# A two-layer CIN tower: blocks in pairs, wide GpSimd sums, two alternating VectorE chains, ScalarE 13 quads ahead

**Profile.** One profiled execution on the slowest core, in us unless ns is written; L12 is line 12 of the kernel. 1 busy time (PEld: TensorE's weight loads), 2 busy tenths in 40 slices (PEclk: granted clock), 3 DMA queues, 4 the chain that ended last, 5 costly groups with the idle time before them and its releaser, 6 DMA issues.

```text
span 964.3 us, 15480 instructions
## 1 busy us (share of the span) xinstructions
PE 884.2 (92%) x3452; PEld 635.7 (66%) x3452; DVE 795.0 (82%) x2259; ACT 639.5 (66%) x2167; POOL 851.1 (88%) x770
## 2 busy tenths in 40 slices
PE   0048999999999999999999999999999999999998
PEld 0016676677777666777766666677777777777773
DVE  3025889988988999888989898899999999999982
ACT  2015676777767667777676677777777777777772
POOL 6755999999999999999999999998888889888890
PEclk9988999999999999999999999999999999999999
DMA  7032221112221111112221111202221111110000
GB/s 189 13 107 78 104 77 57 38 52 79 90 96 56 60 56 56 50 44 77 93 98 51 58 59 52 63 29 83 85 95 65 59 57 60 56 50 1 1 0 1
DMA packets 26527, 60.14 MB, mean 62 GB/s; under 512 B 4568, under 2 KB 11960, under 8 KB 22489
## 3 DMA queue, kind: packets, MB, share of 16 engines
q1 hardware_dynamic: 22361, 57.27, 17.7%
q0 software_dynamic: 4096, 2.11, 1.7%
HBM read 55.17 MB, written 4.20 MB: 62 GB/s over the span
## 4 chain that ended last, share of the span: by engine, by line
POOL 33%; PE 30%; issue 26%; DVE 5%; DMA 3%; ACT 2%; POOLq 0%; SPq 0%; DVEq 0%; ACTq 0%
POOL part L248 22%; POOL emb L235 10%; PE ps L686 4%; PE vec_sums L696 4%; DVE chain L575 4%; PE act_sums L698 4%; PE act_sums L697 4%; PE act_sums L696 4%; PE vec_sums L697 4%; PE vec_sums L698 4%; DMA x_shift<-x_rows 2%; ACT scaled L422 2%; DVE z L509 1%; PE vec_sums L789 1%; POOL cur L265 1%
## 5 line engine op out<-in xcount | busy, mean ns | idle before, releaser
L422 ACT ACTIVATE scaled<-act_sums,xs 128x128 f32<-128x128 f32 x2048 | 584.2, 368 | 254.2 <-PE act_sums L698 238.7
L575 DVE SCALAR_TENSOR_TENSOR chain<-vec_sums,xs,chain 128x128 f32<-128x128 f32 x1536 | 420.6, 341 | 0.0
L248 POOL TENSOR_TENSOR part<-part,scaled 128x512 f32<-128x512 f32 x256 | 329.2, 1286 | 1.7 <-ACT scaled L422 1.0
L696 PE MATMUL vec_sums<-w_lo,cur_hi 128*128 128x512 f32 x512 | 239.0, 467 | 6.4 <-DVE chain L575 2.9
L248 POOL TENSOR_TENSOR part<-scaled 128x512 f32<-128x512 f32 x128 | 168.7, 1318 | 58.9 <-ACT scaled L422 37.4
L575 DVE SCALAR_TENSOR_TENSOR chain<-vec_sums,xs,part 128x128 f32<-128x128 f32 x512 | 144.1, 344 | 85.2 <-POOL part L248 54.5
L696 PE MATMUL act_sums<-w_lo,cur_hi 128*128 128x512 f32 x512 | 201.8, 394 | 1.5 <-DVE cur_lo L537 1.5
L697 PE MATMUL vec_sums<-w_hi,cur_hi 128*128 128x512 f32 x512 | 200.5, 392 | 0.0
L698 PE MATMUL vec_sums<-w_hi,cur_lo 128*128 128x512 f32 x512 | 200.5, 392 | 0.0
L698 PE MATMUL act_sums<-w_hi,cur_lo 128*128 128x512 f32 x512 | 200.4, 391 | 0.0
L697 PE MATMUL act_sums<-w_hi,cur_hi 128*128 128x512 f32 x512 | 200.1, 391 | 0.0
(11 more groups left out here) (71 smaller groups left out, 334.2 us busy)
## 6 DMA issues: line engine op xcount, KB each, us to landing
x_shift<-x_rows SPq DMA_DIRECT2D x31, 1024.0 KB
x_four<-x_rows SPq DMA_DIRECT2D x31, 256.0 KB
x_shift<-x_rows SPq DMA_DIRECT2D x31, 256.0 KB
x_rows<-xt SPq DMA_DIRECT2D x16, 256.0 KB, 2.5
emb<-tbl,ids_sb POOLq DMA_INDIRECT x128, 5.2
w_raw<-w SPq DMA_DIRECT2D x4, 512.0 KB, 6.4
wt<-W_top SPq DMA_DIRECT2D x2, 512.0 KB, 6.1
picks_sb<-picks SPq DMA_DIRECT2D x1, 384.0 KB, 4.2
```

Of the source, the lines that this page charges most:

```text
L248: nc.gpsimd.tensor_tensor(part[:, sb], scaled[:, sb, 0] if n == 0 else part[:, sb], scaled[:, sb, n + 1], ALU.add).then_inc(part_added, 1)
L422: last = nc.scalar.activation(scaled[:, e % 2, n, i, :], act_sums[:, bank, i * MAPS:(i + 1) * MAPS], ACT.Copy, scale=xs[:, sc, QUAD * n + ...
L575: last = nc.vector.scalar_tensor_tensor(out=chain[:, sb, i, :], in0=vec_sums[:, bank, i * MAPS:(i + 1) * MAPS], scalar=xs[:, sc, QUAD * (S ...
L696: nc.tensor.matmul(bank, hi, w1_lo[:, maps], start=True, stop=False)
```

**Starting point.**

| | before |
|---|---|
| time, median of 3 runs | 969.51 us (966.81 to 973.98) |
| time of the profiled execution | 966.14 us |
| its span | 964.3 us |
| mean granted TensorE clock | 0.991 |
| PE busy | 884.2 us (92%) |
| POOL (GpSimd) busy | 851.1 us (88%) |
| DVE (VectorE) busy | 795.0 us (82%) |
| ACT (ScalarE) busy | 639.5 us (66%) |
| chain that ended last | POOL 33%, PE 30%, issue 26%, DVE 5% |

**Reference program.**

```python
e = jnp.stack([tbl_f[ids[:, f]] for f in range(32)], axis=1)      # (512, 32, 32)
# CIN, x0 = prev = e; filter_0 (1, 32*32, 128), filter_1 (1, 32*128, 128)
for W in (filter_0, filter_1):
    z = jnp.einsum('bhd,bmd->bhmd', x0, prev).reshape(b, h * m, d)
    cur = jax.nn.relu(jnp.einsum('bpd,pn->bnd', z, W[0]))
    prev = cur
    outs.append(cur)
z = jnp.sum(jnp.concatenate(outs, axis=1), axis=-1)               # (512, 256)
h = jnp.concatenate([z, dense_ctx], axis=1)
h = jnp.maximum(h @ W_top1 + b_top1, 0.0)
h = jnp.maximum(h @ W_top2 + b_top2, 0.0)
y = h @ W_top3
```

**Modification.** The four blocks of a strip are taken in two pairs. ScalarE's scaled quads of a pair lie side by side, so that a GpSimd sum is 1024 wide; GpSimd sums the four quads and then also the four lanes, down to one 128-wide `part` for each block. VectorE adds its products straight onto it in `cur1`, one chain for each block of the pair, alternating; the folds behind are gone. ScalarE's quads run 13 ahead of VectorE's in place of four. Layer 0 runs two strips ahead, `cur0` and `xs` have three buffers. The factor common to the layer-0 products is copied to PSUM by ScalarE (a new copy of 128x512 each strip), and the product is in three pieces. The loads of a strip are 12 DMAs of 32 partitions in place of three, issued up to two strips ahead. `w1_raw` shares memory with `scaled`. All loops are unrolled.

```diff
-QUADS = FIELDS // QUAD
-SCALED = 4
-SUMMED = QUADS - SCALED
+HALF = 8
+SLOTS = 16
+LEAD = 13
 ACT_BANKS = 2
 VEC_BANKS = 4
-PIECES = 2
+PIECES = 3
 W1_PARTS = 4
 EARLY = 48
-TURN_STEPS = (5, 6)
-TURN_BLOCK = 2
-GATHERS = 4
+GATHERS = 2
+POOL_STEPS = 5
+STTS = HALF * QUAD
+CUR = 3
+TILE_SLOTS = (7, 8, 10, 11)
+FAR_SLOT = 13
+TURN_SLOT = 3
+FAR_HIGH_SLOT = 7
+XS_SLOT = 1
...
+        scaled = sb("scaled", [P, 2, QUAD, 2, QUAD * MAPS])
+        part = sb("part", [P, 2, 2, MAPS])
...
+        w1_raw = scaled[:, 1].rearrange("p q b n -> p (q b n)")
...
+        def place(unit):
+
+            pair, r = divmod(unit, HALF)
+            return pair // 2, 2 * (pair % 2) + r % 2, r // 2
...
+            def add_pair(p):
+                halves = scaled[:, p % 2]
+                total = halves[:, 0]
+                for n in range(1, QUAD):
+                    pool.wait_ge(act_scaled, HALF * p + 2 * n + 2)
+                    if n > 1:
+                        pool.wait_ge(part_added, POOL_STEPS * p + n - 1)
+                    nc.gpsimd.tensor_tensor(total, total, halves[:, n], ALU.add).then_inc(part_added, 1)
+                four = total.rearrange("p b (h n) -> p b h n", n=MAPS)
+                pool.wait_ge(part_added, POOL_STEPS * p + 3)
+                nc.gpsimd.tensor_tensor(total[:, :, 0:2 * MAPS], total[:, :, 0:2 * MAPS],
+                                        total[:, :, 2 * MAPS:4 * MAPS], ALU.add).then_inc(part_added, 1)
+                pool.wait_ge(part_added, POOL_STEPS * p + 4)
+                if p >= 2:
+                    pool.wait_ge(chained, STTS * (p - 2) + 2)
+                nc.gpsimd.tensor_tensor(part[:, p % 2], four[:, :, 0], four[:, :, 1],
+                                        ALU.add).then_inc(part_added, 1)
 
...
+            for p in range(PAIRS):
+                for n in range(done, min(done + GATHERS, total)):
+                    gather(n)
...
+            def load_shift(a):
+                t, s = a // PER_TILE, a % 2
                 sp.wait_ge(x_stored[s], (t + 1) * 2 * DMA)
-                first = x_rows[bass.ds(a, 1), 0:1, :].rearrange("o f c -> (o f) c")
-
-                sp.dma_start(x_four[:, s], bass.AP(first.tensor, first.offset,
-                                                   [[0, SHIFTS // ST], [COLS, FIELDS], [1, COLS]]),
-                             ).then_inc(shift_in[s], DMA)
-                sp.dma_start(x_shift[:, s, FAR], bass.AP(first.tensor, first.offset + SHIFTS * COLS,
-                                                         [[0, SHIFTS // ST], [COLS, FIELDS], [1, COLS]]),
-                             ).then_inc(shift_in[s], DMA)
-
-                sp.dma_start(x_shift[:, s, 1:].rearrange("p t c -> p (t c)"),
-                             bass.AP(first.tensor, first.offset,
-                                     [[ST * COLS, SHIFTS // ST], [COLS, FIELDS], [1, ST * COLS]]),
-                             ).then_inc(shift_in[s], DMA)
-
-            def step(a, s, tile=None):
-
-                if isinstance(a, int) and a == STRIPS - 1:
-                    return
-
-                sp.wait_ge(z_ready, PIECES * a)
-                load_shift(a + 1, (a + 1) // PER_TILE if isinstance(a, int) else tile, 1 - s)
-                turn = turned_in(a)
-                if turn is not None:
-                    store_x(turn)
+                if a >= 2:
+                    sp.wait_ge(z_ready, PIECES * (a - 1))
+                at = x_rows[a, 0:1, :]
+                for sq in range(SHIFTS // ST):
+                    rows = slice(sq * FIELDS, (sq + 1) * FIELDS)
+                    sp.dma_start(x_four[rows, s], bass.AP(at.tensor, at.offset, [[COLS, FIELDS], [1, COLS]]),
+                                 ).then_inc(four_in[s], DMA)
+                    sp.dma_start(x_shift[rows, s, 1:].rearrange("p t c -> p (t c)"),
+                                 bass.AP(at.tensor, at.offset + ST * sq * COLS,
+                                         [[COLS, FIELDS], [1, ST * COLS]]),
+                                 ).then_inc(shift_in[s], DMA)
+                for sq in range(SHIFTS // ST):
+                    rows = slice(sq * FIELDS, (sq + 1) * FIELDS)
+                    sp.dma_start(x_shift[rows, s, FAR],
+                                 bass.AP(at.tensor, at.offset + SHIFTS * COLS, [[COLS, FIELDS], [1, COLS]]),
+                                 ).then_inc(shift_in[s], DMA)
...
+            def copy_four(a):
+                s = a % 2
+                act.wait_ge(four_in[s], (a + 1) // 2 * FOUR_DMAS * DMA)
+                act.wait_ge(z_ready, PIECES * a)
+                nc.scalar.copy(ps_four[:], x_four[:, s]).then_inc(four_ready, 1)
+
...
+            def step(a):
                 turn = turned_in(a)
+                for slot in range(SLOTS):
+                    j = SLOTS * a + slot + LEAD
+                    if 0 <= j < UNITS:
+                        scale_quad(j)
+                    if slot == XS_SLOT and a + 1 < STRIPS:
+                        take_xs(a + 1)
+                    if slot == TURN_SLOT and turn is not None:
                         copy_x(turn)
+                    if slot == FAR_HIGH_SLOT and a + 2 < STRIPS:
+                        far_high(a + 2)
+                    if a == -1 and slot == FIRST_FOUR_SLOT:
+                        copy_four(1)
+                    if slot == FOUR_SLOT and a + 3 < STRIPS:
+                        copy_four(a + 3)
+                    if slot == FAR_SLOT and a + 2 < STRIPS:
+                        take_cur0(a + 2)
...
+            def product(a, piece):
+
+                s = a % 2
                 if piece == 0:
+                    dve.wait_ge(shift_in[s], (a + 1) // 2 * SHIFT_DMAS * DMA)
+                    dve.wait_ge(four_ready, a)
                     dve.wait_ge(l0_done, a)
                     dve.wait_ge(far_ready, a)
...
+            def chain_quads(g):
+
                 for i in range(QUAD):
+                    for blk in range(2):
+                        unit = 2 * g + blk
+                        c, e, q = place(unit)
+                        p = unit // HALF
+                        if i == 0:
+                            dve.wait_ge(vec_sums_ready, unit + 1)
+                        first = q == 0 and i == 0
+                        nth = 2 * QUAD * g + 2 * i + blk
+                        if first and blk == 0:
+                            dve.wait_ge(part_added, POOL_STEPS * (p + 1))
+                            if c == 0:
+                                dve.wait_ge(xs_ready, 1)
+                        if not first:
+                            dve.wait_ge(chained, nth - 1)
+                        nc.vector.scalar_tensor_tensor(
+                            out=cur1[:, c % 2, e, :],
+                            in0=vec_sums[:, unit % VEC_BANKS, i * MAPS:(i + 1) * MAPS],
+                            scalar=xs[:, c % CUR, QUAD * (QUAD + q) + i, e:e + 1],
+                            in1=part[:, p % 2, blk, :] if first else cur1[:, c % 2, e, :],
+                            op0=ALU.mult, op1=ALU.add).then_inc(chained, 1)
+
+            def step(a):
+                if a >= 1:
+                    dve.wait_ge(xs_ready, a + 1)
+                for m in range(HALF):
+                    if a >= 0:
+                        chain_quads(HALF * a + m)
+                    if a + 2 < STRIPS:
+                        if m < PIECES:
+                            product(a + 2, m)
+                        if m == 4:
+                            far_low(a + 2)
+                        if m == 6:
+                            take_cur0(a + 2)
+                            add(acc0, acc0_done, a + 2, ps0[:])
+                    if m == 5 and a >= 1:
+                        add1(a - 1)
...
+            def quad_for_act(j):
+                c, e, q = place(j)
+                if j % (2 * HALF) == 0:
+                    pe.wait_ge(cur0_lo_ready, c + 1)
+                if j >= ACT_BANKS:
+                    pe.wait_ge(act_scaled, j - ACT_BANKS + 1)
+                quad(act_sums[:, j % ACT_BANKS, :], c, e, q).then_inc(act_sums_ready, 1)
+
+            def quad_for_vec(i):
+                c, e, q = place(i)
+                if i >= VEC_BANKS:
+                    g, blk = divmod(i - VEC_BANKS, 2)
+                    pe.wait_ge(chained, 2 * QUAD * g + 2 * (QUAD - 1) + blk + 1)
+                quad(vec_sums[:, i % VEC_BANKS, :], c, e, QUAD + q).then_inc(vec_sums_ready, 1)
 
             def top_early(m):
 
                 cols = slice(m * P, (m + 1) * P)
                 nc.tensor.matmul(ps_h1[m], wt1_ctx[:, cols], ctx_sb[:], start=True, stop=False)
                 nc.tensor.matmul(ps_h1[m], wt1[:, 0, cols], pooled[:, 0, :], start=False, stop=False)
 
+            def step(a):
                 turn = turned_in(a)
+                for slot in range(SLOTS):
+                    unit = SLOTS * a + slot
+                    if unit >= 0:
+                        quad_for_vec(unit)
```

(186 more changed lines are left out.)

179 lines of the change are left out of this document (21 added, 158 removed).

**Effect.** The edit saved 5.3% of the run time.

The changed kernel takes 917.6 us (median of 4 runs, 917.03 to 918.58) against 968.16 us: ratio 0.947, 95% interval 0.9445 to 0.9501. Its profiled span is 916.8 us against 964.3 us, at a granted clock of 0.994.

What follows compares the result with a forecast made beforehand. GpSimd was taken to bound the kernel while gathering, TensorE nearly so after. Gains of 35 us in the strips, 7 at the start and 3 at the end made 45: 969.5 - 45 = 924 us, range 902 to 952.

Steps and rivals of the forecast that it cites:

- GpSimd's time per strip: While gathers are issued, GpSimd bounds the strips at 27.5 us (own work 27.2); without folds it needs 23 us.
- TensorE's floor: TensorE nearly bounds strips after the gathers: 26.4 us a strip against 25.7 us of matmuls, untouched by the change.
- A term sized too small: the strips: All 30 strips come near TensorE's floor, from 27.05 us on average to 25.9, giving back 35 us.
- pile-ups on VectorE: Small stalls in the strips where VectorE's products, the low part and the sums pile up, leaving strips at 25.9 us.
- The feared rival: VectorE's alternating add chains can't issue back to back: 27.8 us a strip, 990 us; slower by over 1% given 0.07.
- The start: Second strip's load holds everything 21.4 us; twelve smaller loads and ScalarE quads filling the wait gain 7 us.
- The end: After the last strips, 3 us gained since the last folds go, though 13 quads are left to VectorE alone.
- lose time on its products: In the strips, VectorE keeps its 64 scaled adds and should lose time on the layer-0 products; no separate size given.
- the 13 quads of lead: 13 ScalarE quads must run before VectorE's first, at ScalarE's pace; at the end 13 are left to VectorE alone.

**Why the prediction held, and where its steps missed.**

**The main cause: GpSimd's time per strip came under TensorE's.** The forecast said that GpSimd held the strips at 27.5 us while it gathered (27.2 us of its own work), that TensorE's floor was 25.7 us, and that dropping the folds would bring every strip near the floor. That is what happened: the strips went to 25.7 us while gathering and 25.6 after, and the 30 strips gave back 42.6 us of the 47.5 us between the two spans. GpSimd's work fell from 27.2 us a strip to 22.6 (the forecast said 23). It is shown from both sides. With GpSimd's folds thinned to one column and no other instruction of the strips edited, the kernel before went from 969.0 to 926.4 us, its strips at 25.67 us. With four sums of the folds' sizes given back to GpSimd for each pair of blocks, the changed kernel went from 917.6 to 994.0 us, its strips at 29.35 us while gathering and still 25.6 us once the gathers were over.

That holds while rows are gathered, 35.9 us of the 42.6. In the last ten strips, after the gathers, the pace went from 26.3 to 25.7 us, 6.7 us in all, though GpSimd had had room there (22.7 us of work a strip), and the changed kernel with the sums given back keeps 25.6 us a strip with 23.6 us of GpSimd work in it. There GpSimd's load was not the limit. Thinning the folds brought these strips to 25.7 us too, so what they cost was most likely the wait of the next `part` behind them; that was not separated.

**A term sized too small: the strips.** The forecast allowed 0.2 us a strip for pile-ups on VectorE and took 35 us. Almost none came: TensorE's matmuls wait 0.4 us in all for VectorE's chain, the strips took 25.64 us on average in place of 25.9, and the term was 42.6 us. The floor behind it was added up with four layer-0 matmuls at 0.86 us; the row reads x2, 0.86 us for two, and a strip has eight, so the sum is right though its wording isn't. The feared rival, that alternating chains in which each add waits for the one two before it can't be issued back to back, did not occur: eight adds take 2.07 us from start to start, before and after.

**The start: the sum about right, its parts not.** The forecast took 7 us gained at the start; it was 6.0. But twelve loads in place of three, put alone into the kernel before, brought the second strip's `cur0` 12.7 us forward and the time down by 13.5 us, and the rest of the change gave about 6.7 us of that back (71.7 us there, 78.4 in the changed kernel). Two lines that take the second and third `cur0` show where, of the changed kernel without the copy of the factor to PSUM and of the one with a lead of 8 quads in place of 13:

```profile
L350 ACT ACTIVATE cur_hi<-ps x2: 617/632/647, 74.8 to 102.3; 128x512 fp32r<-128x512 f32 x2
L350 ACT ACTIVATE cur_hi<-ps x2: 617/633/649, 75.3 to 104.8; 128x512 fp32r<-128x512 f32 x2
```

Without the copy the second `cur0` comes 3.6 us earlier, with the shorter lead 3.1 us earlier, and 3.6 + 3.1 = 6.7. Each was taken off alone, so that they add up is not shown. With three loads in the changed kernel the time is 937.1 us, 19.5 us more, nearly all before the strips run steadily (the third `cur0` comes 19.0 us later): the kernel now wants its loads two strips ahead, so two slow ones lie in a row, 21.5 and 22.8 us. The row behind this is the DMA engines' mean busy share of 0.26 at 83 GB/s while such loads run (78 to 100 us with three loads a strip), against 0.88 while the twelve run (53 to 63 us). The Trainium skill ("DMA: Bandwidth & Descriptors", "Rules for kernel authors") says that an outermost dimension of fewer than 16, such as a broadcast of c copies, confines a DMA to at most c engines. By that rule the old loads, whose outermost dimension is 4, keep to 4 of 16 engines, a quarter, and the trace's 0.26 agrees.

**The end: a small miss.** The forecast took 3 us gained, since the folds go; from the last `cur0` to the end it was 1.1 us lost.

**A step that was missing: wide GpSimd sums lengthen VectorE's work.** The forecast said only that VectorE should lose time on its products; it gave that no term, and it had no step by which the wide sums make VectorE's work longer. With the common factor read from SBUF again and ScalarE's copy left out, the changed kernel took 936.3 us, 18.7 us more: products of 2.14 us in place of 1.21 and a subtraction of 2.74 us in place of 1.00 kept VectorE busy 99% of the time, at 26.57 us a strip. In the old kernel with thin folds the same reads from SBUF did not hold the strips (25.67 us): there products and subtraction took 4.9 us a strip, here 7.8, beside GpSimd sums of 1.3 us there and 2.4 us and more here. That the length of the sums is the reason was not isolated. So the copy to PSUM, 0.61 us of idle ScalarE time a strip, is worth 18.7 us; without it the change still gains 32.7 us. The Trainium skill ("GPSIMD Engine Reference", "Key points") says that GpSimd shares its SBUF interfaces with VectorE and collides with VectorE instructions that have two SBUF inputs; these rows agree.

**The other missing step: the lead is a condition and not only a cost.** The forecast charged the 13 quads of lead to fill and drain. With a lead of 8 the changed kernel took 1036.5 us, 119 us more: wide sums reduce a pair only once its last quads are scaled, so 2.4 + 1.3 + 0.75 us of GpSimd and a chain of VectorE stand behind that quad. Once a strip TensorE idles about 2 us, after some of these stops it also runs at half clock for over 3 us, and the strips take 29.3 us. Fewer but later sums are worth their time only with the slack that hides their latency.

So of the four parts that could be told apart, GpSimd's relief is the gain (42.5 us with the folds thinned), the split loads add 13 to 20 us, the factor in PSUM keeps 18.7 us of it, and without the lead (119 us) the change would be a loss. They don't add up one by one, since each was measured with the others present or absent. Unrolling was not tried alone; the split loads in the kernel before left its steady strips, loops and all, where they were, and the strips of the kernel before with thinned folds reached TensorE's floor with its loops in place, so no part of the steady pace needs it.

**What to carry to other kernels.**

Add up each engine's work per iteration, gathers included, and compare it with the pace that the trace shows: where the two agree (27.2 and 27.5 us here) that engine is the bound, even beside another that is 92% busy, and the next engine's sum (25.6) says how much can be had. When small sums are merged into wide ones, check two prices: the neighbour that has both sources in SBUF may take longer beside them (2.14 us in place of 1.21 here; a source in PSUM ended that), and the result comes later (give the producer more lead). Look at the first loads separately: one with a short outermost dimension may be hidden in the loop and still hold the start for some 21 us, as it did here.

**What the runs showed of the hardware.**

- A GpSimd add of 1024, 512, 256 and 128 columns (f32) took 2.40, 1.29, 0.74 and 0.45 us where undisturbed, about 2.15 ns a column and 0.2 us fixed. Beside a busy VectorE some last much longer: a 128-wide fold of the kernel before took 0.46 us at the median and 0.94 on average, and one of one or two columns 0.20 us at the median and, while rows were gathered, 0.57 on average. So cutting columns alone saved less than the width suggests.
- A VectorE instruction with both sources in SBUF seems to wait through the GpSimd sum that is running: the 32x512 subtraction takes 0.68 us undisturbed, 1.94 us on average beside sums of 1.28 us (0.68 + 1.26) and 2.74 us beside sums of 2.4 to 2.7 us (0.68 + 2.06). In the changed kernel it took 1.00 us on average beside the same wide sums, where it starts late in one: begun at 301.92 us, with the sum ending at 302.49, it took 1.12. That is read off lengths and was not isolated.
- A pause of 2.3 us in a TensorE that otherwise ran on was followed, about 1.2 us after it restarted, by 3.4 us at the lower of its two clock levels (granted 0.52; 0.43 us for each 512-column matmul in place of 0.23). Such a pause did that only sometimes: of seven of 1.7 to 2.2 us idle in 200 us, three were followed by such a stretch. It made the way to the next pause 1.1 us longer.
